# A second engine on the first normalisation, earlier first scores, and a residual added on TensorE in an attention-plus-experts kernel

**Trace summary.** How to read it: one execution, slowest core, us unless ns; L and a number is a source line. 1 busy time by engine, 2 the same in 40 slices (tenths; PEclk the granted TensorE clock), 3 DMA queues, 4 the chain that set the end, 5 groups by cost and what they waited for, 6 DMA issues and landing times.

```text
span 1034.3 us, 17005 instructions
## 1 busy us (share of the span) xinstructions
PE 1004.9 (97%) x5833; PEld 441.6 (43%) x5865; DVE 842.5 (81%) x1283; ACT 860.0 (83%) x1168; POOL 350.7 (34%) x432
## 2 busy tenths in 40 slices
PE   6999999999999999999999999999999999999997
PEld 4676666666666666667222222222222222222222
DVE  4767878778887887785798999989999999999943
ACT  7877667676767667667999999999999999999985
POOL 5795666656575665746100010001000001000010
PEclk9999999999999999999999999999999999999999
DMA  6432322415132241412421222122221222212103
GB/s 196 132 113 63 103 56 58 102 31 144 31 101 60 58 117 31 116 35 69 116 58 43 58 56 57 47 55 54 57 59 42 58 55 52 63 45 58 29 22 87
DMA packets 102955, 72.11 MB, mean 70 GB/s; under 512 B 25737, under 2 KB 87878, under 8 KB 102870
## 3 DMA queue, kind: packets, MB, share of 16 engines
q1 hardware_dynamic: 102870, 71.04, 26.4%
HBM read 53.12 MB, written 15.59 MB: 66 GB/s over the span
## 4 chain that ended last, share of the span: by engine, by line
PE 72%; ACT 18%; issue 3%; DVE 3%; POOL 0%; another core or an unknown queue 0%; ACTq 0%; DVEq 0%; POOLq 0%
ACT p_ring L844 17%; PE psum L1014 15%; PE psum L993 10%; PE psum L957 6%; PE psum L971 6%; PE psum L919 5%; PE psum L921 5%; PE psum L920 5%; PE psum L935 5%; PE psum L943 4%; PE psum L940 4%; PE psum L941 4%; DVE neg_max_half L1275 1%; PE psum L1042 1%; DVE ffn_t L1221 1%
## 5 line engine op out<-in xcount | busy, mean ns | idle before, releaser
L844 ACT ACTIVATE p_ring<-psum 128x1024 f32<-128x1024 f32 x512 | 494.3, 1031 | 22.9 <-PE psum L993 14.6
L1245 DVE TENSOR_REDUCE neg_max_half<-psum 128x2 f32<-128x1024 f32 x240 | 294.2, 1226 | 46.6 <-PE psum L971 36.3
L1014 PE MATMUL psum<-p_ring,v_sb 128*9 128x512 f32 x2048 | 267.6, 594 | 0.2 <-ACT o_sb L835 0.2
L1275 DVE TENSOR_REDUCE neg_max_half<-psum 128x1 f32<-128x512 f32 x304 | 199.9, 684 | 76.1 <-PE psum L957 61.4
L801 ACT ACTIVATE h_hi<-psum,cols 128x512 fp32r<-128x512 f32 x192 | 132.4, 690 | 115.1 <-PE psum L921 114.3
L659 POOL TENSOR_TENSOR h_lo<-h_split,h_hi 128x512 fp32r<-128x512 f32 x128 | 166.1, 1300 | 153.3 <-ACT h_split L804 153.0
L993 PE MATMUL psum<-q_stack,k_stack 51*128 51x512 bf16 x1024 | 198.4, 385 | 6.8 <-ACT p_ring L844 6.0
L971 PE MATMUL psum<-k_max_stack,q_max_stack 48*128 48x512 bf16 x720 | 182.3, 378 | 0.0
L993 PEld LDWEIGHTS psum<-q_stack,k_stack 51*128 51x128 bf16 x1024 | 49.1, 92 | 311.7 <-ACT p_ring L844 300.6
L1249 DVE TENSOR_REDUCE neg_max_half<-psum 128x1 f32<-128x512 f32 x240 | 161.1, 671 | 0.0
L613 POOL CAST neg_max_parts<-neg_max_rest 128x16 bf16<-128x16 f32 x32 | 6.5, 203 | 452.7 <-DVE neg_max_rest L1258 452.5
(11 more groups left out here) (117 smaller groups left out, 964.0 us busy)
## 6 DMA issues: line engine op xcount, KB each, us to landing
expert_w_bc<-expert_w_dram SPq DMA_DIRECT2D x64, 256.0 KB, 4.8
k_rows_dram<-qk_parts SPq DMA_DIRECT2D x24, 256.0 KB, 2.8
q_max_stack<-q_rows_dram SPq DMA_DIRECT2D x64, 96.0 KB, 2.5
k_max_stack<-k_rows_dram SPq DMA_DIRECT2D x64, 96.0 KB, 2.5
q_stack<-q_rows_dram SPq DMA_DIRECT2D x64, 96.0 KB, 2.5
k_stack<-k_rows_dram SPq DMA_DIRECT2D x64, 96.0 KB, 2.5
q_rows_dram<-qk_parts SPq DMA_DIRECT2D x8, 384.0 KB, 2.6
xz<-in_L_attn_z_dram SPq DMA_DIRECT2D x8, 256.0 KB, 4.8
```

Of the source, the lines that this page charges most:

```text
L844: act.activation(p_sb[:, n % PR, a, :, :].rearrange("p h t -> p (h t)"), scores_bank[s % 2], ACT.Exp, scale=SCALE).then_inc(S("P"), 1)
L1014: i = pe.matmul(o_bank[at:at + VR, :], v_sb[:, b * KT + kt, 2 * (p % PB) + hh, :], p_sb[:, n % PR, a, hh, :], start=(kt == 0), stop=(kt == ...
L1245: dve.tensor_reduce(flat[:, at[0]:at[1] + 1:at[1] - at[0]], psum[:, 5 * TG:7 * TG].rearrange("p (u t) -> p u t", u=2), AX.X, ALU.max, nega ...
L1275: dve.tensor_reduce(mx[:, p % MXR, c, hh * NT + t:hh * NT + t + 1], early_bank[m % 2], AX.X, ALU.max, negate=True).then_inc(S("R"), 1)
```

**Timings so far.**

- time, median of three (us): 1038.07
- time of the profiled execution (us): 1036.06
- its span (us): 1034.3
- TensorE matmul busy: 1004.9 us, 97%
- VectorE busy: 842.5 us, 81%
- ScalarE busy: 860.0 us, 83%
- GpSimd busy: 350.7 us, 34%
- TensorE busy in 40 to 456 us (experts): 412.22 of 416.00 us
- TensorE, ScalarE busy in 600 to 1019 us (attention): 414.94 and 400.90 of 419.00 us
- TensorE, VectorE, ScalarE busy in 1019 to 1034.3 us: 9.15, 5.38 and 4.64 of 15.30 us
- granted TensorE clock of the whole, as a share: 0.998

**Task.**

```python
def reference(z, ln_w, ln_b, W_qkv, b_qkv, W_proj, b_proj, W1, b1, W2, b2, Wr, br):
    # z: (4, 1024, 128); W1: (8, 128, 512); W2: (8, 512, 128); Wr: (128, 8)
    xn = layernorm(z)                                   # eps 1e-5, no affine
    zn = layernorm(xn) * ln_w + ln_b
    q, k, v = split(zn @ W_qkv + b_qkv)                 # 16 heads of 8
    msa = softmax(q @ k.T / sqrt(8)) @ v                # per batch and head, 1024 x 1024
    s = xn + msa @ W_proj + b_proj
    logits = xn @ Wr + br
    w = softmax(where(logits >= second largest logit, logits, -inf))
    h = gelu(xn @ W1[e] + b1[e])                        # exact gelu, e = 0..7
    f = sum over e of w[:, e] * (h @ W2[e] + b2[e])     # all eight experts are computed
    return xn + s * silu(f)
```

**Change tried.** Four things are altered. (1) In the first group ScalarE normalises only tiles 0 and 1 and VectorE tiles 2 and 3; TensorE turns tiles 2 and 3 first and waits for ScalarE's only before tile 0. (2) In the preparation of the first group, ScalarE's copies of the first two weights move from slot 9 to slots 3 and 11, VectorE's low parts of them from slot 12 to slots 9 and 13, and TensorE's first up product of each expert waits for the low part of W1 only, with the wait for that of W2 moved to the first down product. (3) The first two sets of scores are issued between the last experts' down products, the second set into banks 5 and 6 instead of 2 and 3, so that it no longer waits for VectorE's last product from banks 2 and 3; that wait stands ahead of block 1 now. (4) For groups 6 and 7 the residual, which lies in `y`, is added into the projection's bank by a TensorE product with the identity (`project_x`), and VectorE's two passes (sum, then gate) become one (`sum_gate`); TensorE's order there becomes: residual 6, the last turn of the head outputs, projection 6, residual 7, the turns of the last heads, projection 7, and then the last heads' parts of both.

```diff
...
     HS = E * SC
+    ACT_TILES = TT // 2
     HR = 4
...
         o_bank = bank[4]
+        second_bank = psum[:, 5 * TG:7 * TG]
+
+        def scores_at(s):
+
+            return second_bank if s == 1 else scores_bank[s % 2]
         early_bank = [bank[6], bank[7]]
...
                     wait(act, "nwt", g, 2, 1)
-                    for t in range(TT):
+                    for t in range(TT if g else ACT_TILES):
                         i = act.activation(xz[:, t, :], xz[:, t, :], ACT.Identity, scale=nwt[:, 1, t:t + 1],
...
                 pieces[at + 1] = [lambda n=n: weights_hi(n, 1)]
-            prepare_first(pre, experts, {9: hi(range(2)), 12: hi(range(2, 4)), 24: hi(range(4, 6))})
+            prepare_first(pre, experts, {3: hi([0]), 11: hi([1]), 12: hi(range(2, 4)), 24: hi(range(4, 6))})
             expert_phase(experts, pre, first=pieces)
...
                     act.wait_ge(S("S"), s + 1)
-                    act.activation(p_sb[:, n % PR, a, :, :].rearrange("p h t -> p (h t)"), scores_bank[s % 2],
+                    act.activation(p_sb[:, n % PR, a, :, :].rearrange("p h t -> p (h t)"), scores_at(s),
                                    ACT.Exp, scale=SCALE).then_inc(S("P"), 1)
...
                 def t1():
-                    wait(pe, "xn", g, 1, 1)
+                    if g == 0:
+                        pe.wait_ge(S("xn_v"), 1)
+                    else:
+                        wait(pe, "xn", g, 1, 1)
                     wait(pe, "wT", g, 1, 0)
-                    for t in range(TT):
+                    for t in (range(TT) if g else [*range(ACT_TILES, TT), *range(ACT_TILES)]):
+                        if g == 0 and t == 0:
+                            pe.wait_ge(S("xn"), 1)
                         m = pe.transpose(b5[:, t * P:(t + 1) * P], xz[:, t, :], ident[:, :])
...
                         if isinstance(g, int) and g == 0 and i % HC == 0:
-                            n = 2 * (i // HC) + 2
-                            pe.wait_ge(S("w_lo"), n)
+                            pe.wait_ge(S("w_lo"), 2 * (i // HC) + 1)
                         gelu_done(pe, g, i - 2)
...
                             wait(pe, "stt", g, E, e - 1)
+                            if g == 0:
+                                pe.wait_ge(S("w_lo"), 2 * e + 2)
                         o = bank[2 + e % 2][:, :]
...
-            beside = {}
-            for m in range(EARLY):
-                beside.setdefault(EARLY_AT[m], []).append(lambda m=m: early_scores(m))
-            prepare_first(pre, experts)
-            expert_phase(experts, pre, extra=beside)
-
-
             def scores(s, singles):
...
                     rows = slice(HALF * hh, HALF * hh + SROWS)
-                    i = pe.matmul(scores_bank[s % 2][:, hh * TG:(hh + 1) * TG], k_s[rows, slot, kt * P:(kt + 1) * P],
+                    i = pe.matmul(scores_at(s)[:, hh * TG:(hh + 1) * TG], k_s[rows, slot, kt * P:(kt + 1) * P],
                                   q_s[rows, slot, a * TG:(a + 1) * TG], start=True, stop=True)
...
                     max_scores(u)
+
+            def first_scores():
+
+                pe.wait_ge(S("h32"), NG * HS)
+                pe.wait_ge(S("hf"), NG * E)
+                scores(0, ())
+
+            def second_scores():
+
+                pe.wait_ge(S("R"), EARLY)
+                pe.wait_ge(S("wT"), NG)
+                scores(1, ())
+
+            beside = {NG * HT: [first_scores], NG * HT + 1: [second_scores]}
+            for m in range(EARLY):
+                beside.setdefault(EARLY_AT[m], []).append(lambda m=m: early_scores(m))
+            prepare_first(pre, experts)
+            expert_phase(experts, pre, extra=beside)
+
...
                 rows = slice(0, D) if g < BESIDE else slice(0, D - 2 * DH)
-                i = pe.matmul(project_bank(g)[:, :], wp_sb[rows, :], heads[rows, g, :], start=True, stop=g < BESIDE)
+                i = pe.matmul(project_bank(g)[:, :], wp_sb[rows, :], heads[rows, g, :], start=g < BESIDE, stop=g < BESIDE)
                 if g < BESIDE:
                     i.then_inc(S("tp"), 1)
+
+            def project_x(g):
+
+                wait(pe, "xf", 0, 0, g + 1)
+                wait(pe, "y", 0, 0, g - 1)
+                pe.matmul(project_bank(g)[:, :], ident[:, :], y[:, g, :], start=True, stop=False)
...
-            pe.wait_ge(S("h32"), NG * HS)
-            pe.wait_ge(S("hf"), NG * E)
             for n in range(BLOCKS):
...
                 at = 2 * (n - ENDS_FROM)
-                scores(2 * n, halves[0])
+                if n > 0:
+                    scores(2 * n, halves[0])
                 for step in ends.get(at, []):
                     step()
-                if n == 0:
+                if n == 1:
                     pe.wait_ge(S("stt"), NG * E)
-                scores(2 * n + 1, halves[1])
+                if n > 0:
+                    scores(2 * n + 1, halves[1])
                 if n > 1:
...
                     step()
+            project_x(BESIDE)
             last_out()
-            for g in range(BESIDE, NG):
-                project(g)
+            project(BESIDE)
+            project_x(NG - 1)
             for a in range(2):
                 last_turn(a)
+            project(NG - 1)
             for step in (project_last, y_turn):
...
                     i.then_inc(S("mom"), 1)
+
+                def normalise_rest():
+                    wait(dve, "nwt", g, 2, 1)
+                    for t in range(ACT_TILES, TT):
+                        i = dve.tensor_scalar(xz[:, t, :], xz[:, t, :], nwt[:, 1, t:t + 1], nwt[:, 5, t:t + 1],
+                                              ALU.mult, ALU.add)
+                    i.then_inc(S("xn_v"), 1)
...
                                       .broadcast_to([P, TT, H, DH]), ALU.add).then_inc(S("vd"), 1)
-                return {0: [x_here, spread(0, 1)], 1: [spread(1, 4)], 3: [moments], 12: [low_x], 15: [router_top],
+                return {7: [] if g else [normalise_rest], 0: [x_here, spread(0, 1)], 1: [spread(1, 4)], 3: [moments], 12: [low_x], 15: [router_top],
                         17: [router_weights], 18: [router_sum], 19: [router_done],
...
                 beside.setdefault(EARLY_TURN[p], []).append(lambda p=p: max_turn(p))
-            prepare_first(pre, experts, {12: lo(range(2)), 14: lo([2]), 17: lo([3]), 27: lo([4]), 29: lo([5])}, AHEAD_V)
+            prepare_first(pre, experts, {9: lo([0]), 13: lo([1]), 14: lo([2]), 17: lo([3]), 27: lo([4]), 29: lo([5])}, AHEAD_V)
             expert_phase(experts, pre, first={2 * (n - 6) + 3: lo([n]) for n in range(6, 2 * E)}, extra=beside, foremost=passes)
...
             def gate_y(g):
+                wait(dve, "gated", 0, 0, g + 1)
+                wait(dve, "y", 0, 0, g + 1)
+                dve.tensor_tensor(y[:, g, :], y[:, g, :], ffn[:, g, :], ALU.mult).then_inc(S("yg"), 1)
+
+            def sum_gate(g):
+                wait(dve, "tp", 0, 0, g + 1)
                 if g < NG - 1:
...
                     dve.wait_ge(S("silu"), 1)
-                wait(dve, "y", 0, 0, g + 1)
-                dve.tensor_tensor(y[:, g, :], y[:, g, :], ffn[:, g, :], ALU.mult).then_inc(S("yg"), 1)
+                dve.scalar_tensor_tensor(y[:, g, :], project_bank(g)[:, :], col(C_BP), ffn[:, g, :],
+                                         ALU.add, ALU.mult).then_inc(S("yg"), 1)
...
             for g in range(BESIDE, NG):
-                sum_y(g)
-                gate_y(g)
+                sum_gate(g)
             for g in range(BESIDE, NG):
```

**After the run.** Run time stayed within half a per cent, down by 0.37%.

The changed kernel takes 1034.18 us (median of 6, 1034.00 to 1035.72); the kernel before, timed beside it, 1038.07 us (1037.43 to 1039.39). The ratio is 0.9963, with a 95% interval of 0.9952 to 0.9974: 3.9 us less. The two profiled executions differ by much less, 1034.3 us of span before and 1032.2 us after. That the medians lie 3.9 us apart and the profiles 2.1 us is the question of this study.

A forecast was written before the change was run, and what follows sets the result against it. TensorE was taken as nearly always busy in the long stages, leaving gains only at three seams waiting on several engines: 1.0 + 1.1 + 0.5 = 2.6 us, so 1035.5 us, range 1033.7 to 1037.3.

The forecast's parts named there:

- a seam shortened shifts all behind it: Whole kernel: time saved at a waiting seam moves everything later forward; three seams sum to 2.6 us.
- a wander of 0.5 us: Timing of the whole kernel: the median of three itself wanders by some 0.5 us.
- Start: First normalisation and weight copies: turned input about 1.3 us earlier, table load near 12.1 instead of 13.0; taken as 1.0 us.
- two turns were to be left after ScalarE's half: Start: with two tiles on ScalarE, only two turns follow it, giving 0.5 of the 1.3 us.
- the first weight arrives in time: Start: one of two weight copies (1.03 us together) should fit into ScalarE's idle time before 6.96.
- The second weight's copy: Start: it stands behind the turned input's copies and costs ScalarE some 0.4 us ahead of its table load.
- Turn: Experts to attention: scores among the last down products let ScalarE start 1.2 us earlier, second set in time; taken as 1.1 us.
- End: Kernel's end: one 0.69 us gate pass leaves VectorE's chain, while TensorE gets two more products; net 0.5 us.
- The last heads' products: End: projection 7 behind the last turns holds them up some 0.6 us, though VectorE's saved sum and gate cover that.
- the first added product: End: of 0.94 us, it fills a TensorE wait of 0.7 us and delays by 0.2.
- The other side, slower by a late weight: Start: first weight after 6.96 holds start-up 1 us or more, end gives nothing; about 1038.5 us, slower given 0.04.
- A changed phase: Attention, within the slower case: a changed phase costs it 1 to 2 us.

The follow-up runs named there:

- the turn's part alone: Kernel before with only the first two sets of scores moved among the last down products, the second into banks 5 and 6: 1035.74 us, ratio 0.9978.
- the start alone: Kernel before with only the first normalisation on two engines, weight copies moved, first up products not waiting for W2's low part: 1038.26 us, ratio 0.9999.
- the end alone: Kernel before with only the residual of groups 6 and 7 added on TensorE and one VectorE pass for sum and gate: 1036.73 us, ratio 0.9987.
- all parts together: Kernel before with the change's whole diff, the changed kernel measured again beside the single parts: 1034.88 us, ratio 0.9968.

**Why the time fell, and where the prediction was right and wrong.**

The forecast was 1035.5 us, 2.6 us less than before, from three seams where TensorE waits on a chain of engines: 1.0 us at the start, 1.1 at the turn from experts to attention, 0.5 at the end. The time fell by 3.9 us, to 1034.18. That lies inside the forecast's range of 1033.7 to 1037.3, in part by luck: the seams gave less than forecast, and the clock of TensorE, for which the forecast had no term, gave more than they fell short.

**The main cause, in two parts.** About 2.1 to 2.3 us come from the three shorter seams: the profiled spans fell from 1034.3 to 1032.2 us, the fastest executions from 1036.06 to 1033.94, and with TensorE's waits at the turn filled with useless products in both kernels the medians are 1036.34 and 1034.07 us. The other 1.6 to 1.8 us come from TensorE's clock. 21 of 27 executions of the kernel before took over 1.0 us more than its fastest, and 18 had a mean granted clock of 0.996 or less. No profile of that kernel fell on one of them. A profile of the kernel with only the start changed did, and shows the clock falling to half for 6.83 us at the turn, behind a stretch in which TensorE was busy for 1.82 of 3.60 us, with 2.9 us lost in the sixteen steps from the first exponential to the 17th. Seven useless products in those waits of the kernel before took its median from 1038.18 to 1036.34 us (interval of the ratio 0.9974 to 0.9992, so 0.8 to 2.7 us) with every seam as it was, and none of 11 executions was over 0.7 us above the fastest. The change does by useful work in part what those products did: two sets of scores move among the down products, and TensorE's idle time between 492.0 and 502.5 us falls from 2.09 us in the profile before to 1.04 us in the one after (both without a fall of the clock). With the turn's part alone 1 of 9 executions was over 1.0 us above the fastest; with the start alone it was 10 of 12, with the end alone 8 of 12. The falls are rarer and not gone: of the 12 executions of the changed kernel in two comparisons 4 were over 1.0 us above the fastest, and the profile of one (1036.46 us) shows the clock at half for 3.41 us at the turn.

**The step that failed: "a seam shortened shifts all behind it", and nothing more.** The forecast took its sum from one profile, in which the clock never fell at the turn. That profile (1036.06 us) lay 2.0 us under the median of the timed executions (1038.07); the forecast allowed the median a wander of 0.5 us and had no term for the rest. As the kernel with its waits filled shows, it was the half-clock stretch, and the turn was the seam that set it. With the turn's part alone the kernel took 1035.74 us, 2.3 us less where 1.1 was forecast: 0.9 is the shift of its 17th exponential, and the rest is put down to the clock, because the executions over 1.0 us above the fastest went from 21 of 27 to 1 of 9.

**Start: 1.0 us forecast; 0.75 to 0.92 us reached the turn in three profiles, nothing in a fourth, and less than that the end.** The turned input came 0.85 us earlier, not 1.3: two turns were to be left after ScalarE's half, but the four took 1.12 us in one piece and only 0.22 us of it lay beside the normalisation, because VectorE's half was ready only 0.28 us before ScalarE's. Another 0.19 us is that the input landed later in the profile after. That the first weight arrives in time held (its copy ran from 6.19 to 6.82 us, ahead of 7.15). The second weight's copy cost ScalarE 0.4 us as said, and so the table load behind both came 0.43 us earlier instead of 0.9, and TensorE waited 0.86 us for ScalarE until 17.00, which it had not before. Behind the turn, all four profiles with this part take 510.8 to 511.0 us from the 17th exponential to the last, and the four without it 510.50 to 510.57: 0.3 to 0.4 us are given back there. The kernel with the start alone changed was not measurably faster in the medians (ratio 0.9999, 0.9989 to 1.0009); by its fastest execution it is worth about 0.5 us, and it left the spread in place (10 of 12 executions over 1.0 us above the fastest). Its profile lost 0.46 us at the end as well (11.70 instead of 11.24 us from the last exponential to the last pass): the clock fell there at 1031.55 us, ahead of the last four turns of 128x128, which took 1.11 instead of 0.66 us.

**Turn: mechanism right, 1.1 us forecast, 0.8 to 0.9 us by the shift.** The first exponential gained 1.26 us against the load of its table, close to the 1.2 read from the rows, and the third lost 0.35 us again: its scores stand behind the last down product, which two sets of scores had delayed. At the 17th the shift owed to the turn is 0.78 us in the changed kernel and 0.89 us with the turn alone. The delay of the third was missing from the sum. The clock, not forecast, came on top.

**End: 0.5 us forecast, 0.72 us measured.** From the last exponential to the last VectorE pass it takes 10.52 instead of 11.24 us, and 10.51 to 10.52 in all four profiles with this part. The last heads' products are indeed held up, by 0.67 us in all; VectorE's four passes in 3.00 us (1027.02 to 1030.02) have become two in 1.61 us. 1.39 less 0.67 is 0.72. The forecast took 0.2 us off for the first added product beside the 0.6 for the others, and the 0.67 us hold both; so the term was sized too small.

**The other side, slower by a late weight, occurred once in part.** The first weight came in time in all four profiles that have the start's part. But in the changed kernel's execution of 1036.46 us ScalarE waited 0.73 us for a later weight's transfer, its table load came at 13.34 us (13.00 in the profile before), and the start's whole gain at the turn was 0.03 us. How often this happens no run shows, since it leaves no mark on the clock. A changed phase did not cost attention 1 to 2 us; it cost 0.3 to 0.4.

The Trainium skill, TensorE: Matmul & The Clock Gate, section "What's actually happening", says that the array's clock is gated to half by default, that activity releases the gate, and that traces hold two levels only; the traces here agree, with 1.0 and 0.5 and nothing between. The same section of the Trainium skill adds that the window over which activity is watched runs freely and does not restart with the kernel. That fits executions of one program at 1036.06 and at 1039.63 us, though no run here shows that window itself. By the Trainium skill, TensorE: Matmul & The Clock Gate, section "Terms", the penalty is about the throttled time times the share of the clock taken away, an estimate of 3.4 us for 6.83 us and 1.7 us for 3.41 us; measured were 2.9 and 1.6 us.

**What to carry to other kernels.**

Where a profile is 0.2% faster than the median of the timed executions, compare the times and mean clocks of the executions before sizing anything: here 1.6 to 1.8 us of 3.9 lay in executions that the first profile was not one of. A turn between two stages in which TensorE waits several times in a row (here 1.78 of 3.60 us) can cost far more than its waits, because the work behind it runs at half clock, and moving useful products into it (or, to find out, useless ones) makes that rarer or takes it away. A seam's gain is read some steps behind it and not at the first: here the first exponential gained 1.26 us and the third lost 0.35 of it again, because the moved work delayed what it waits for.

**What the runs showed of the hardware that was not expected.**

- TensorE's clock fell to half in the middle of a kernel without any long idle: the longest wait of the products there was 0.53 us, with 1.82 of 3.60 us busy. The busy share of such a stretch alone does not tell a fall: from 492.0 to 495.6 us TensorE was busy for 2.31 and 2.29 us in the kernel before and with the end alone, where the clock stayed up, and for 2.87 us both with the turn alone, where it stayed up, and in the changed kernel's profile of 1036.46 us, where it then fell.
- At the start the profile gives a granted clock of 1.00, though the clock is not up: the first up products of 128x512 take 0.63 us each, and 0.40 us later. The trace's record of the clock begins only when it rises, at 17.3 us before and 15.1 us after (14.4 to 17.3 us in the eight profiles).
- Two executions of all parts together took 1.7 us longer than the fastest (1035.61 and 1035.63 against 1033.94) at a mean clock of 0.998 or more. No profile fell on one, so their cause is open; a late weight at the start, worth 0.9 us in the one profile that shows it, would leave the mean clock as it is but explains only half. With the end alone 8 of 12 executions were over 1.0 us above the fastest, as was to be expected of a kernel whose turn is untouched, but only 2 by more than 3 us (10 of 27 before); its interval, 0.3 to 2.4 us faster, holds the 0.7 us of the end.
- The 0.3 to 0.4 us that the start's part costs in attention arise at the same sixteen to twenty-two of 512 exponentials in every profile that has this part, up to 0.29 us each in both directions, and at none in the profiles without it. What lies at them was not found.
